# Edge MLP: one row transfer per step in place of one per edge tile; the lookup of the edge rows inside the first edge pass; first node stage with its additions on DVE and its bias added by PE

## The edit

- Edge MLP: the rows are gathered by step and no longer by tile, so POOL starts 832 transfers and not 784. DVE then adds a whole group of 8 steps in one instruction of 512 columns, in place of 8 instructions of 64 columns whose slots come from a table; the table of slots (its computation, its way through DRAM and its loading) goes. ACT places the indices of 10 groups ahead of the loop and not of 6.
- First edge pass: the 7 lookup transfers are issued ahead of the last 12 groups of gathers and not after them. The decoding (now of both ends of an edge) and two sets of PE transposes are done between the last steps, not after them.
- First node stage: the sum of h_neigh and x moves from POOL to DVE. The bias is no longer added by POOL; PE adds it to its bank by a matmul with three bf16 rows whose sum is the bias. DVE builds these rows once, ahead of the first batch's result.

```diff
--- before.py
+++ after.py
@@ -45,6 +45,7 @@
 CTILE_GROUPS = -(-ET // CG)
 CROUNDS = CSTEP_GROUPS // CRING
 LAG = -(-(CSLOTS - CG - USED) // CG)
+AHEAD = CRING - 3
 AW = 132
 H, HD = 4, 32
 EH = 64
...
@@ -245,11 +245,11 @@
         s1T = tab_rows(CG * P).rearrange("p (k c) -> p k c", k=2)
         bias2 = tab_rows(CG * EH // 2, 3).bitcast(BF16)
         ones3 = tab_rows(P // 2, 3).bitcast(BF16)
-        step2_slot, step2_offset, step2_node = (tab_rows(STEPS, 1).bitcast(I32) for _ in range(3))
+        step2_offset, step2_node = (tab_rows(STEPS, 1).bitcast(I32) for _ in range(2))
         keep = NT * 3 * EH // 2
         assert at[0] <= keep
         rel2 = tabf[:, keep:keep + COLS]
-        dst2_t = tabf[:, keep + COLS:keep + 2 * COLS].bitcast(I32)
+        dst2_s = tabf[:, keep + COLS:keep + 2 * COLS].bitcast(I32)
 
         pair = [ctx.enter_context(nc.psum_tensor(f"pair{n}", [P, 1024], F32)) for n in range(4)]
         bank = [pair[n // 2][:, (n % 2) * 512:(n % 2 + 1) * 512] for n in range(8)]
@@ -709,13 +709,14 @@
         l0_placed, l0_logit, l0_wide, l0_sum, l0_v, l0_p = (
             sem(f"l0_{n}") for n in ("placed", "logit", "wide", "sum", "vector", "prob"))
         l0_acc = [sem(f"l0_acc{u}") for u in range(G)]
-        (sort_rows, sort_T, sort_kept, sort_written, sort_last, sort_lastB, sort_steps, sort_rel, sort_relT, sort_slots, sort_nodes,
+        (sort_rows, sort_T, sort_kept, sort_written, sort_last, sort_lastB, sort_steps, sort_rel, sort_relT, sort_nodes,
          sort_out) = (sem(f"sort_{n}") for n in (
-             "rows", "T", "kept", "written", "last", "last_spread", "steps", "rel", "rel_T", "slots", "nodes", "out"))
+             "rows", "T", "kept", "written", "last", "last_spread", "steps", "rel", "rel_T", "nodes", "out"))
         sort_got = sem("sort_got", False)
         sort_rows_out = sem("sort_rows_out")
         rel_out = junk[:, 1, :].bitcast(BF16)[:, 0:COLS]
-        turned, late = [], {}
+        turned, late, decoded = [], {}, []
+        LOOKED_UP = (ITERS - 3) * RING
 
         def unrolled(step):
 
@@ -828,10 +829,6 @@
                     dve.wait_ge(sort_kept, 2 * len(turned))
                     columns = now.bitcast(I32)
                     last_i = key[:, :].bitcast(I32)
-                    ch(v.tensor_scalar(out=dst2_t.rearrange("q (p b) -> q b p", b=SORT // P),
-                                       in0=columns.rearrange("q (b p) -> q b p", p=P)[:, :, 0:COLS * P // SORT],
-                                       scalar1=(1 << KEY_BITS) - 1, scalar2=None, op0=ALU.bitwise_and))
-                    yield
                     ch(v.tensor_scalar(out=last_i, in0=columns, scalar1=KEY_BITS + 7, scalar2=63,
                                        op0=ALU.logical_shift_right, op1=ALU.bitwise_and))
                     yield
@@ -865,33 +862,44 @@
                     ch(v.tensor_scalar(out=node, in0=node, scalar1=float(NT - 1), scalar2=None, op0=ALU.min))
                     ch.wait()
                     v.tensor_copy(part_i[:, :], node).then_inc(sort_nodes, 1)
-                    for m in (8 * CSLOTS, 4 * CSLOTS, 2 * CSLOTS, CSLOTS):
+                    assert now_at[0] < LOOKED_UP
+                    while now_at[0] < LOOKED_UP + RING - 1:
                         yield
-                        ch(v.tensor_scalar(out=counts, in0=e, scalar1=float(m), scalar2=float(-m), op0=ALU.is_ge, op1=ALU.mult))
+
+                    def decode(rows, first_bank, out):
                         ch.wait()
-                        ch(v.tensor_add(e, e, counts))
-                        ch.wait()
-                    v.tensor_copy(slot_i[:, :], e).then_inc(sort_slots, 1)
-                    while not late.get("gathered"):
+                        decoded.append((now_at[0], rows, first_bank))
+                        dve.sem_inc(sort_rel, 1)
+                        n = len(decoded)
                         yield
-                    picked = key[:, 0:COLS].bitcast(I32)
+                        yield
+                        dve.wait_ge(sort_relT, n)
+                        ch(v.tensor_copy(out[:, 0:512], bank[first_bank]))
+                        ch(v.tensor_copy(out[:, 512:COLS], bank[first_bank + 1][:, 0:COLS - 512]))
+
+                    picked, other_end = key[:, 0:COLS].bitcast(I32), now[:, 0:COLS].bitcast(I32)
+                    src2, dst2 = then[:, 0:COLS], key[:, 0:COLS]
                     dve.wait_ge(sort_got, 16 * SB)
+                    ch.wait()
+                    ch(v.tensor_scalar(out=other_end, in0=picked, scalar1=(1 << KEY_BITS) - 1, scalar2=None, op0=ALU.bitwise_and))
+                    ch.wait()
                     ch(v.tensor_scalar(out=picked, in0=picked, scalar1=KEY_BITS, scalar2=(1 << KEY_BITS) - 1,
                                        op0=ALU.logical_shift_right, op1=ALU.bitwise_and))
-                    ch.wait()
-                    src2 = then[:, 0:COLS]
+                    yield
+                    ch.wait()
                     ch(v.tensor_copy(src2, picked))
                     ch.wait()
+                    ch(v.tensor_copy(dst2, other_end))
                     for b in range(SB):
                         at = slice(b * P, (b + 1) * P)
-                        last = v.tensor_scalar(out=src2[:, at], in0=src2[:, at], scalar1=base[:, b:b + 1], scalar2=None, op0=ALU.subtract)
-                    last.then_inc(sort_rel, 1)
-                    late["rel"] = src2
-                    dve.wait_ge(sort_rel, 1)
+                        ch(v.tensor_scalar(out=src2[:, at], in0=src2[:, at], scalar1=base[:, b:b + 1], scalar2=None, op0=ALU.subtract))
+                    ch.wait()
                     v.tensor_copy(rel_out, src2).then_inc(sort_rows_out, 1)
-                    dve.wait_ge(sort_relT, 1)
-                    v.tensor_copy(rel2[:, 0:512], bank[4])
-                    ch(v.tensor_copy(rel2[:, 512:COLS], bank[5][:, 0:COLS - 512]))
+                    to_rel, to_dst = decode(src2, 4, rel2), decode(dst2, 6, dst2_s)
+                    for _ in zip(to_rel, to_dst):
+                        yield
+                    for _ in to_dst:
+                        pass
                     ch.wait()
 
                 sort = sorting()
@@ -952,19 +960,24 @@
                     add = back(ITERS - 1, g)
                     for u in range(G):
                         add(u)
-                late["gathered"] = True
-                next(sort, None)
+                assert next(sort, None) is None and len(decoded) == 2
 
             @block.gpsimd
             def _(pool):
                 pool.wait_ge(t0_out[0], 16 * ((NB + 1) // 2))
                 pool.wait_ge(t0_out[1], 16 * (NB // 2))
-                edge_rounds(pool, lambda i, g, past, left: gather(pool, i, g, past, t0, D + 2, l0_placed))
+                for g in range(RING):
+                    gather(pool, 0, g, g, t0, D + 2, l0_placed)
+                with pool.Fori(1, ITERS - 3) as i:
+                    for g in range(RING):
+                        gather(pool, i, g, RING, t0, D + 2, l0_placed)
                 pool.wait_ge(sort_steps, 1)
                 pool.wait_ge(sort_written, 16)
                 for b in range(SB):
                     at = bass.IndirectOffsetOnAxis(ap=put_i[:, :, :].rearrange("p a b -> p (a b)")[:, b:b + 1].bitcast(U32), axis=0)
                     q_.indirect_dma_start(key[:, b * P:(b + 1) * P], None, sorted_dram, at).then_inc(sort_got, 16)
+                for k in range(LOOKED_UP, GROUPS):
+                    gather(pool, k // RING, k % RING, RING, t0, D + 2, l0_placed)
 
             @block.sync
             def _(sp):
@@ -973,11 +986,9 @@
                 with nc.allow_non_contiguous_dma(reason="step tables"):
                     sp.wait_ge(sort_nodes, 1)
                     sp.dma_start(step2_node_dram.rearrange("(b p) -> p b", p=P), part_i[:, :]).then_inc(sort_out, 16)
-                    sp.wait_ge(sort_slots, 1)
-                    sp.dma_start(step2_slot_dram.rearrange("(b p) -> p b", p=P), slot_i[:, :]).then_inc(sort_out, 16)
                 sp.wait_ge(sort_rows_out, 1)
                 sp.dma_start(rel2_dram.rearrange("(b p e) -> p b e", p=P, b=SB), rel_out.rearrange("p (b e) -> p b e", b=SB)).then_inc(sort_out, 16)
-                sp.wait_ge(sort_out, 48)
+                sp.wait_ge(sort_out, 32)
 
             @block.scalar
             def _(act):
@@ -1038,12 +1049,17 @@
                         turn(*turns[k])
                     if k == late["last"][0]:
                         spread_last(late["last"][1])
+                    for n, (at, rows, first_bank) in enumerate(decoded):
+                        if k == at:
+                            turn_decoded(n, rows, first_bank)
+
+                def turn_decoded(n, rows, first_bank):
+                    pe.wait_ge(sort_rel, n + 1)
+                    for b in range(SB):
```

(105 more changed lines are left out.)

## What the kernel has to compute

```python
# layer 0
logits = leaky(h_trans[src] @ a_src + h_trans[dst] @ a_dst)
exp_l = exp(logits); denom = segment_sum(exp_l, dst)
h_neigh = segment_sum(exp_l / (denom[dst] + 1e-09) * h_msg[src], dst)
out0 = leaky((x + h_neigh) + (x * h_neigh @ W2_w.T + W2_b))   # first node stage
x = layernorm(x + out0)
# layer 2 (edge MLP): sums per ROW = src, so it needs the edges in the order of src
e = concatenate([h[row], h[col]], axis=1)
e = silu(e @ We1 + be1)
e = silu(e @ We2 + be2)
agg = segment_sum(e, row)
```

## Baseline

| | us |
|---|---|
| median of 3 runs | 5723.64 (5718.27 to 5724.34) |
| the profiled execution's own time | 5708.85 |
| its span in the profile | 5706.7 |
| POOL busy | 3923.9 (69%) |
| PE busy | 3409.3 (60%) |
| DVE busy | 2927.0 (51%) |
| ACT busy | 1594.7 (28%) |
| mean granted TensorE clock | 0.632 of full speed |

### One profiled run, no edit

How to read it: one execution, slowest core, us unless ns; L and a number is a source line. 1 busy time by engine, 2 the same in 40 slices (tenths; PEclk the granted TensorE clock), 3 DMA queues, 4 the chain that set the end, 5 groups by cost and what they waited for, 6 DMA issues and landing times. The chain is left out here.

```text
span 5706.7 us, 82190 instructions
## 1 busy us (share of the span) xinstructions
PE 3409.3 (60%) x18182; PEld 2830.1 (50%) x18183; DVE 2927.0 (51%) x10386; ACT 1594.7 (28%) x5833; POOL 3923.9 (69%) x4079
## 2 busy tenths in 40 slices
PE   4444444357777777779999999444444454444443
PEld 3333333356666666667777777333333343333333
DVE  6887777576777777733333333333333343333335
ACT  2334333346666666621111113200000010000001
POOL 3777777756777777367777770577777747777773
PEclk7555555578888888855555556655555565565555
DMA  4222122213333333121112110111111121111111
GB/s 121 53 53 53 53 53 56 48 53 107 105 105 105 105 105 105 50 58 53 55 52 55 54 54 11 53 53 52 52 52 52 52 57 53 53 52 52 52 52 51
DMA packets 204308, 358.63 MB, mean 63 GB/s; under 512 B 80818, under 2 KB 117248, under 8 KB 204052
## 3 DMA queue, kind: packets, MB, share of 16 engines
q0 software_dynamic: 142944, 296.35, 19.1%
q1 hardware_dynamic: 61108, 59.21, 3.4%
HBM read 328.97 MB, written 26.33 MB: 62 GB/s over the span
## 5 line engine op out<-in xcount | busy, mean ns | idle before, releaser
L2153 POOL DMA_INDIRECT arena<-table_gcn,idx_now x1568 | 1492.3, 952 | 712.0 <-issue 419.6
L2200 PE MATMUL pair<-arena,hotf 128*128 x3328 | 751.9, 417 | 1096.5 <-DMA arena<-table_gcn,idx_now 1095.4
L2200 PEld LDWEIGHTS pair<-arena,hotf 128*128 128x128 f32 x3328 | 702.1, 321 | 1239.1 <-issue 1239.1
L646 POOL DMA_INDIRECT arena<-table_attention,idx_now x832 | 810.9, 975 | 272.4 <-issue 190.2
L646 POOL DMA_INDIRECT arena<-table_key_value,idx_now x832 | 786.7, 946 | 273.2 <-issue 217.4
L2227 DVE TENSOR_TENSOR acc<-acc,pair 128x1024 f32 x208 | 253.9, 1221 | 1340.2 <-PE pair L2203 1340.0
L1770 POOL DMA_INDIRECT arena<-table_edge_mlp,idx_now x784 | 752.1, 959 | 261.5 <-issue 211.5
L1034 PE MATMUL pair<-wide,hotf 128*128 128x130 f32 x1664 | 430.3, 438 | 631.3 <-ACT wide L998 631.2
L1034 PEld LDWEIGHTS pair<-wide,hotf 128*128 128x128 f32 x1664 | 368.2, 325 | 696.7 <-ACT wide L998 696.7
L2162 ACT COPY idx_now<-src_t 128x8 int32 (+1 forms) x204 | 39.3, 197 | 1878.7 <-PE pair L2203 1867.5
L1908 DVE TENSOR_TENSOR hot<-pair,arena 128x64 f32<-128x64 f32 x832 | 133.3, 224 | 635.6 <-DMA arena<-table_edge_mlp,idx_now 624.4
(11 more groups left out here) (360 smaller groups left out, 5931.2 us busy)
## 6 DMA issues: line engine op xcount, KB each, us to landing
arena<-rel_dram SPq DMA_DIRECT2D x52, 512.0 KB, 3.7
arena<-table_gcn,idx_now POOLq DMA_INDIRECT x1568, 2.5
arena<-table_attention,idx_now POOLq DMA_INDIRECT x832
arena<-table_key_value,idx_now POOLq DMA_INDIRECT x832
arena<-table_edge_mlp,idx_now POOLq DMA_INDIRECT x784, 2.4
table_attention<-arena SPq DMA_DIRECT2D x13, 512.0 KB, 2.9
table_gcn<-acc SPq DMA_DIRECT2D x26, 256.0 KB, 2.3
table_key_value<-hot SPq DMA_DIRECT2D x7, 512.0 KB, 2.9
```

What stands on the lines that cost most here:

```text
L646: q_.indirect_dma_start(ring[:, slot, 0:width], None, table, bass.IndirectOffsetOnAxis(ap=idx_now[:, slot:slot + 1].bitcast(U32), axis=0)) ...
L2153: q_.indirect_dma_start(conv_ring[:, slot * D:(slot + 1) * D], None, table, bass.IndirectOffsetOnAxis(ap=idx_now[:, slot:slot + 1].bitcast ...
L2200: t_.matmul(window[:, bass.ds(offset * D, D)], hot8[:, g % 2, u, :], conv_ring[:, bass.ds(slot * D, D)], start=False, stop=False)
```

## On the chip

About level: a run takes 0.46% more time than it did.

| | us | ratio to before |
|---|---|---|
| before, median of 8 runs | 5721.82 (5718.27 to 5727.94) | |
| changed, median of 8 runs | 5749.62 (5745.68 to 5751.06) | 1.0046 (1.0035 to 1.0057) |

The changed kernel is 28 us slower. The profiled executions have spans of 5738.2 us (changed) and 5706.7 us (before), 31.5 us apart.

What follows compares the result with a forecast made beforehand. The prediction took POOL's gathers to set the edge MLP's pace. Its terms, edge MLP +6, first pass +1 and first node stage -2, summed to +5 us, giving 5729 us, with 5714 to 5744 us in 8 cases of 10.

Steps and rivals of the forecast that it cites:

- POOL's gathers set the edge MLP's pace, 48 more at 1.264 us each are 61 us: Edge MLP: POOL's 784 gathers take 989.8 us while DVE waits for them; 48 added gathers cost 61 us of issue.
- saves 0.6 us once, since DVE waits anyway: Edge MLP: DVE's single wide addition saves 0.6 us once only, because DVE waits for gathers.
- The six groups after the last gather, 56 us, go under the gathers: Edge MLP's tail: six groups at PE's pace of 9.3 us, 56 us, now run under the gathers, leaving 61 - 56 = 5 us.
- Placing ten groups of indices costs 1.5 us: Edge MLP's start: the first gather waits for 10 groups of indices, not 6, about 1.5 us more.
- The lookups inside the pass give nothing, +1 us: End of first pass: last attention gather 8.7 us later, its own tail as long as the decoding that goes: about +1 us.
- The first node stage gives 2 us: First node stage: 18 us less stretch beside POOL, against 9 us of additions and about 4 us of bias rows: -2 us.
- part of the stretch is overlapped: First node stage: some of DVE's stretch beside POOL is overlapped, so the stage counts as only -2 us.
- If DVE's contention is wholly on the path, 5712 us: Strongest faster case: node stage gives 7 us, MLP's tail shrinks by more than six groups, the rest nothing: 5712 us.
- the shorter MLP tail: Edge MLP, in the faster case: tail shrinks by more than six groups, as last steps need fewer PE products; no size given.
- steps that don't overlap the longer gathering, 14 us: Slower case, edge MLP: PE's steps don't overlap the longer gathering as assumed, and the MLP costs 14 us.

## Afterwards

### Why the prediction was wrong

I forecast 5729 us, with a range of 5714 to 5744 us and the likeliest outcome a change within 0.2%; it became 5749.62 us, 0.46% slower. The main cause of the slowdown: in the edge MLP, a POOL gather (an indirect transfer of 128 rows) is now held in nearly every group of steps by DVE's one-hot comparison, a 128x1024 instruction of 1.21 us with both inputs in SBUF. A held gather ends 0.82 us after the comparison and not 0.94 us after its own start. The traces show 99 such gathers, 45 us too long together, where the kernel before had 26 and 12 us; so the change added 33 us. Exchanging two DVE calls in the changed kernel, with every instruction kept, cut the 45 us to 11 us and took the kernel from 1.0046 to 0.9982 of before. Making the comparison with eight short 128x128 instructions cut them to 3 us and took the kernel to 0.9972.

- *POOL's gathers set the edge MLP's pace, 48 more at 1.264 us each are 61 us.* The first half is right: DVE waits 771.5 us for them now, and waited 624.4 us before. The step that failed is the second: I carried the old pace, 1.264 us, over to a changed DVE program. The pace became 1082.4/831 = 1.303 us. The 0.944 us of a gather and the 0.30 us between two are the same; the mean gather rose from 959 to 998 ns, by holds. Even the old 1.264 us contained some: the 12 us spread over 784 gathers. I wrote that the single wide addition "saves 0.6 us once, since DVE waits anyway". It was this 0.6 us in every group that shifted the comparison from just behind a gather's start to about 0.65 us ahead of the next (before: 1.15 us ahead), where nearly every group has a gather held by about 0.45 us. DVE was off the critical path in its time, not in what it held.
- *The six groups after the last gather, 56 us, go under the gathers.* Right: the stretch from the last gather to the next stage's first shrank by 54.8 us. Without the extra 33 us the stage would have cost 5 us, against 6 forecast; with the two calls exchanged it cost 5.2 us over before (1175.7 against 1170.5 us from the stage's first gather to the next stage's first).
- *Placing ten groups of indices costs 1.5 us.* The one wait grew from 22.9 to 23.6 us: 0.7 us.
- *The lookups inside the pass give nothing, +1 us.* Right: the last gather of the first pass comes 10.0 us later, and the tail behind it, up to the node stage's first instruction, fell from 19.1 to 10.4 us; together +1.3 us.
- *The first node stage gives 2 us.* Mis-sized: it gave 7.9 us (104.1 to 96.2), and with this stage alone put back it took 104.2 us again. The terms were near: DVE's instructions got about 18 us shorter without POOL beside them, as estimated, the 13 additions it took over cost 8.9 us (forecast 9) and the bias rows about 3 us (forecast 4). The mistake was to cut the 5 us that this leaves to 2 because "part of the stretch is overlapped". I had seen the contention with POOL (1137 ns for a 128x512 operation where 690 ns is usual, 14.8 us in all). The 128x4 operation after the statistics took about as much; before:

```profile
L692 DVE SCALAR_TENSOR_TENSOR stat<-mv,stat 128x4 f32<-128x4 f32 x13 | 10.8, 829 | 0.4
```

and changed:

```profile
L1132 DVE SCALAR_TENSOR_TENSOR arena<-arena 128x512 f32<-128x512 f32 x13 | 9.0, 691 | 0.4
...
L692 DVE SCALAR_TENSOR_TENSOR stat<-mv,stat 128x4 f32<-128x4 f32 x13 | 2.2, 168 | 0.4
```

- *If DVE's contention is wholly on the path, 5712 us.* The sum doesn't come out: 7 us from the node stage, with "the rest nothing", give 5717 us; the shorter MLP tail that was named beside it had no price, so no row stands behind the other 5 us. The node stage did give 7.9 us.
- *On the slower side I named steps that don't overlap the longer gathering, 14 us.* That did not happen; the slowdown came another way. In both stages DVE and POOL slow each other, and I looked for this only where POOL computes, not where POOL starts transfers.

The Trainium skill, "SBUF — State Buffer", section "Who interferes with whom", says that a DVE instruction with two SBUF inputs contends with a GpSimd instruction that reads SBUF, and that one with at most one SBUF input outside the 2-port modes does not. By that rule, this trace agrees if starting an indirect transfer counts as such a read (of its column of indices, which is my reading and was not measured by itself): gathers are held under the comparison, and not under additions that read one input from PSUM. The single-input 128x128 comparisons held gathers too, by up to 0.10 us; no trace shows in which mode these ran, so this case doesn't decide the second half of the rule. The page adds that `tensor_tensor` was not seen to stall DMA; here it did, for 45 us, 33 of them new.

### What to carry to other kernels

Where POOL's indirect transfers set the pace, look at the max and the mean beside the median of one transfer, and at which DVE instruction runs when the long ones start. A long one that reads all its inputs from SBUF, as the comparison here, holds them for what is left of it. Replace such an instruction by short ones (here eight `tensor_scalar` of 128x128 for one `tensor_tensor` of 128x1024: 45 us of excess length became 3), even if DVE takes longer, where DVE has time. That the pieces be single-input is not shown to matter: no run made the comparison in short pieces with two inputs. A change to anything ahead of such an instruction, also a saving on an engine with idle time, moves it against the transfers, and may cost or give as much as here; so don't carry a pace over to a changed program, but bound it by both cases (0 and the whole instruction per group).

### What the hardware showed that I had not expected

- In the seven kernels with the 1.21 us comparison (before, changed and five variants), 522 gathers started between 0.04 us after its start and 0.13 us before its end. All 522 ended 0.81 to 0.83 us after the comparison, wherever under it they started; they took up to 2.0 us in place of 0.94. Of the 17 that started in its first 0.04 us none was lengthened. So the hold catches a gather shortly after its start and lasts to the end of the instruction.
- It was at work elsewhere too: in the first pass the 832 gathers were 25 us over 0.944 us apiece in the kernel before and 31 us in the changed one. The lengthened ones ended 0.81 to 0.84 us after a DVE instruction under which they had started, of other kinds and lengths than the comparison.
- Between the best and the worst of these orders of DVE's calls the same 832 gathers of the edge MLP took 1049.0 and 1123.7 us from first to last: 75 us of a 5.7 ms kernel hang on tenths of a microsecond in DVE's order. The worst is the changed kernel with its one wide addition split into eight again (5784.61 us).
- Eight 128x64 additions take 1.06 us to the next instruction's start from fixed places and 1.20 us from places read from registers; a sum with a register in its address stood 0.51 us in issue (DVE idle, waiting for nothing that the profile shows) once it was moved right behind them. I had reckoned with neither. The first put a comparison just ahead of a gather's start where I expected it just behind, and the second moved one by 1.2 us where I expected 0.6; two of my four expectations on the comparison's place missed for that.
